# Edge counts of a graph layer: target one-hots moved from ScalarE to VectorE

### Which function is being tuned?

```python
n = x.shape[0]                                    # 1024 nodes, 16384 edges, sorted by dst
loop = jnp.arange(n, dtype=edge_index.dtype)
rows = jnp.concatenate([edge_index[0], loop])
cols = jnp.concatenate([edge_index[1], loop])
adj = jnp.zeros((n, n), dtype=jnp.float32).at[rows, cols].set(1.0)
deg = adj.sum(axis=1)
...
h = x @ W.T + b
return norm @ h
```

### What does the change do?

ScalarE's loop over the visits is gone, and ScalarE only evicts finished blocks. VectorE makes the target one-hots too: one tensor-tensor comparison per pair of chunks, of 128x256 elements, between the iota (repeated over the two chunks) and the targets (each repeated over 128 columns), ahead of the two source comparisons of that pair. VectorE's own copy of four sources into a small tile, with its waits, is gone: each comparison reads its source column from the edge table, at a place given by a register.

```diff
-                with act.Fori(start, end) as v:
...
-                    act.activation(minus_dst, edge_c[:, 1, ds(group * 4, 4)], ACT.Copy, scale=-1.0
-                                   ).then_inc(S("minus_set"), 1)
...
-                        ins = act.activation(away[:, j, :], iota_h[:, m * P:(m + 1) * P], ACT.Abs,
-                                             bias=minus_dst[:, j:j + 1])
...
-                        act.activation(onehot_d[:, pair, :], away[:, pair, :], ACT.Relu, bias=onescol[:, 0:1],
-                                       scale=-1.0).then_inc(S("onehot_d_ready"), 1)
-                start = end
-                if m >= 1:
-                    evict_block(m - 1)
+            for m in range(1, T):
+                evict_block(m - 1)
             evict_block(T - 1)
...
                             pe.wait_ge(*count("onehot_ready", v * 2 + (j // 2 + 1)))
-                            pe.wait_ge(*count("onehot_d_ready", v * 2 + (j // 2 + 1)))
...
-                    dve.wait_ge(*count("onehot_ready", v * 2))
-
-                    dve.tensor_copy(ends[:, :], edge_c[:, 0, ds(group * 4, 4)]).then_inc(S("ends_set"), 1)
-                    dve.wait_ge(*count("ends_set", v + 1))
                     for j in range(4):
                         if j % 2 == 0:
                             dve.wait_ge(*count("onehot_free", v * 2 + (j // 2 + 1)))
-                        ins = dve.tensor_scalar(onehot_s[:, j, :], iota_h[:, :], ends[:, j:j + 1],
+                            dve.tensor_tensor(onehot_d[:, j:j + 2, :],
+                                              iota_h[:, m * P:(m + 1) * P].unsqueeze(1).to_broadcast([P, 2, P]),
+                                              edge_c[:, 1, ds(group * 4 + j, 2)].unsqueeze(2).to_broadcast([P, 2, P]),
+                                              ALU.is_equal)
+                        ins = dve.tensor_scalar(onehot_s[:, j, :], iota_h[:, :], edge_c[:, 0, ds(group * 4 + j, 1)],
                                                 None, ALU.is_equal)
```

More of the change, by code:

```diff
@@ L123, in build @@
         edge_c = sb("edge_c", [P, 2, P])
-        ends = sb("ends", [P, 4])
         gmm = sb("gmm", [NG, 2])
@@ L202, in build @@
         onehot_d = B1[:, 2048:2304].bitcast(BF16).rearrange("p (j n) -> p j n", j=4)
-        away = B1[:, 2304:2560].bitcast(BF16).rearrange("p (j n) -> p j n", j=4)
-        minus_dst = B1[:, 2560:2564]
         XM = ATf[:, 0:4096].rearrange("p (c n) -> p c n", c=K)
@@ L537, in _ @@
             norm(0, 1)
-            act.wait_ge(*count("grow_ready", 1))
             def evict_block(m):
@@ L548, in evict_block @@
                 act.activation(H[:, m, :], PS[:, 4 + m % 3, :], ACT.Copy).then_inc(S("h_done0"), 1)
[L550 to L553, removed]
-                with act.Fori(start, end) as v:
-                    group = nc.s_assert_within(v + delta - SHIFT, 0, NG - 1, skip_runtime_bounds_check_because=
-                                               "the table holds only visits to groups that exist")
-                    act.wait_ge(*count("onehot_d_ready", v * 2))
-                    act.activation(minus_dst, edge_c[:, 1, ds(group * 4, 4)], ACT.Copy, scale=-1.0
-                                   ).then_inc(S("minus_set"), 1)
-                    act.wait_ge(*count("minus_set", v + 1))
-                    for j in range(4):
-                        ins = act.activation(away[:, j, :], iota_h[:, m * P:(m + 1) * P], ACT.Abs,
-                                             bias=minus_dst[:, j:j + 1])
[L564 to L569, removed]
-                        act.activation(onehot_d[:, pair, :], away[:, pair, :], ACT.Relu, bias=onescol[:, 0:1],
-                                       scale=-1.0).then_inc(S("onehot_d_ready"), 1)
-                start = end
-                if m >= 1:
-                    evict_block(m - 1)
+            for m in range(1, T):
+                evict_block(m - 1)
             evict_block(T - 1)
```

### Where does the old version spend its time?

How to read it: one execution, slowest core, us unless ns; L and a number is a source line. 1 busy time by engine, 2 the same in 40 slices (tenths; PEclk the granted TensorE clock), 3 DMA queues, 4 the chain that set the end, 5 groups by cost and what they waited for, 6 DMA issues and landing times.

```text
span 1064.5 us, 15075 instructions
## 1 busy us (share of the span) xinstructions
PE 886.5 (83%) x4395; PEld 611.6 (57%) x4404; DVE 456.0 (43%) x921; ACT 338.6 (32%) x842; POOL 304.7 (29%) x406
## 2 busy tenths in 40 slices
PE   3588898998998599589999898459999999999930
PEld 2233345777673347447777687237677677776620
DVE  4767667225649314733586233941111111111127
ACT  2578777045322121121353401111222222222223
POOL 1400000000123334510000001233555555555437
PEclk9999999999989797699999999558999999999975
DMA  9200000000044696501001002045888878887742
GB/s 280 106 1 0 0 1 1 1 1 1 1 174 182 197 356 159 197 1 40 2 1 39 1 1 90 14 167 177 291 280 275 282 283 295 277 286 255 258 182 85
DMA packets 56807, 139.43 MB, mean 131 GB/s; under 512 B 13288, under 2 KB 14136, under 8 KB 56768
## 3 DMA queue, kind: packets, MB, share of 16 engines
q1 hardware_dynamic: 45632, 126.29, 33.1%
q0 software_dynamic: 11136, 12.62, 5.1%
HBM read 129.68 MB, written 24.38 MB: 145 GB/s over the span
## 4 chain that ended last, share of the span: by engine, by line
PE 60%; DVE 11%; issue 8%; DMA 8%; ACT 6%; POOL 5%; POOLq 1%; SPq 1%; ACTq 0%; DVEq 0%
PE PS L809 13%; PE PS L1121 7%; PE PS L1138 6%; PE PS L778 5%; PE PS L839 4%; DMA XN<-tok_scratch,icur 4%; PE PS L1154 3%; PE PS L903 3%; PE PS L1003 2%; POOL chosen_scratch L483 2%; ACT B L562 2%; PE PS L892 2%; PE PS L918 1%; PE PS L893 1%; PE PS L920 1%
## 5 line engine op out<-in xcount | busy, mean ns | idle before, releaser
L1121 PEld LDWEIGHTS PS<-XN,later 128*128 128x128 f32 x1152 | 148.9, 200 | 40.0 <-issue 22.6
L1558 DVE COPY B<-PS 80x512 f32<-80x512 f32 x72 | 49.4, 686 | 263.2 <-PE PS L1138 263.2
L1121 PE MATMUL PS<-XN,later 128*128 128x80 f32 x1152 | 147.8, 283 | 2.0 <-ACT XN L710 1.6
L416 POOL TENSOR_TENSOR X<-X,BC 128x512 f32<-128x512 f32 x32 | 44.0, 1394 | 346.6 <-DMA BC<-in_L_ffn_beta_dram 198.1
L1138 PE MATMUL PS<-later,XN 128*80 128x512 f32 x288 | 136.1, 595 | 0.0
L718 ACT ACTIVATE XN<-PS,cols_sm 128x80 f32<-128x80 f32 x144 | 39.2, 323 | 238.0 <-PE PS L1121 231.6
L778 PE MATMUL PS<-ident,XN 80*128 80x80 f32 (+1 forms) x400 | 68.7, 300 | 35.0 <-DVE XN L1269 18.5
L483 POOL DMA_INDIRECT chosen_scratch<-B,iout x72 | 68.2, 947 | 81.0 <-POOL iout L479 41.6
L473 POOL DMA_INDIRECT XN<-tok_scratch,icur x72 | 71.0, 986 | 66.1 <-POOL icur L470 60.8
L778 PEld LDWEIGHTS PS<-ident,XN 80*128 80x128 f32 (+1 forms) x400 | 57.9, 207 | 44.1 <-issue 34.2
L1369 DVE TENSOR_SCALAR B<-iota_h,ends 128x1024 bf16<-128x1024 f16 x156 | 67.0, 483 | 26.2 <-PE PS L893 24.3
(11 more groups left out here) (305 smaller groups left out, 1605.9 us busy)
## 6 DMA issues: line engine op xcount, KB each, us to landing
later<-in_L_ffn_W_dram SPq DMA_DIRECT2D x144, 512.0 KB, 4.6
later<-in_L_ffn_w_dram SPq DMA_DIRECT2D x20, 512.0 KB, 7.1
W<-in_L_ffn_w_dram SPq DMA_DIRECT2D x12, 512.0 KB, 10.7
CT<-chosen_scratch SPq DMA_DIRECT2D x8, 512.0 KB, 7.7
W<-in_L_mix_w_qkv_dram SPq DMA_DIRECT2D x3, 1024.0 KB, 11.6
X<-in_x_dram SPq DMA_DIRECT2D x4, 512.0 KB, 5.2
acc_scratch<-zero_f SPq DMA_DIRECT2D x1, 2048.0 KB, 10.3
tok_scratch<-XN SPq DMA_DIRECT2D x1, 2048.0 KB, 8.5
```

Source lines behind the costliest of these rows:

```text
L416: pool.tensor_tensor(X[:, m, :], X[:, m, :], BC[:, row, :], ALU.add).then_inc(S(f"x_biased{n}"), 1)
L1121: ins = pe.matmul(PS[:, 2 + b, j * n:(j + 1) * n], EW1[u][:, k, j:HID:HJ], gt[b][:, k, :], start=(k == 0), stop=(k == K - 1), skip_group_c ...
L1558: dve.tensor_copy(Y1[u], PS[0:C, 4 + u % 2, :]).then_inc(S("ey_done1"), 1)
```

### How fast was the old version?

| | value |
|---|---|
| time, median of 3 | 1070.65 us (1069.89 to 1075.3) |
| profiled execution | 1066.4 us |
| its span | 1064.5 us |
| TensorE busy, whole span | 886.5 us (83%) |
| VectorE busy, whole span | 456.0 us (43%) |
| ScalarE busy, whole span | 338.6 us (32%) |
| TensorE busy from 65 to 140 us | 64.83 of 75 us |
| ScalarE busy from 65 to 140 us | 59.20 of 75 us |
| VectorE busy from 65 to 140 us | 51.36 of 75 us |

### What was predicted before the run?

The prediction took ScalarE to pace the counting stage, then VectorE at nearly the same size; about 3 us from paced visits and about 3 us from block refills gave +5 to +6 us: 1076 us, with 8 chances in 10 for 1066 to 1087.

### Faster or slower?

New time over old: 1.0047, so close to no change.

The change made the kernel slower by half a per cent. The median is 1078.2 us (20 runs) against 1072.3 us of the kernel before (20 runs); the ratio is 1.0047 with a 95% interval of 1.0026 to 1.0068, about +5 us (2.8 to 7.3 us). The ratio compares the fast runs as a whole, without the one of 1086.48 us after the change, and is not the quotient of the two medians.

A forecast was written before the change was run, and what follows sets the result against it.

The forecast's parts named there:

- ScalarE set the pace before: Counting stage, old kernel: ScalarE works 2.38 us of each 2.46 us visit, almost without gap, while VectorE has slack.
- The new comparison takes about 0.36 us back to back: VectorE, counting stage: each of two added 128x256 comparisons costs 0.36 us in sequence, estimated from a 425 ns f32 row.
- the way to a faster kernel that I named: Counting stage: comparison in about 0.2 us, loop's turn hidden, visit about 2.2 us, 1063 us; faster by over 0.5%: 0.20.
- The pace passes from ScalarE to VectorE: Counting stage: VectorE's comparisons, with or without a loop turn, set the visit at 2.47 to 2.63 us against 2.46.
- The turn of the loop remains: VectorE's visit: the copy and its waits go, but a loop turn priced 0.16 us stays unless the sequencer runs ahead.
- The paced visits: Counting stage: 31 of 39 visits, those not opening a block, each grow by 0.09 us, about 3 us.
- The first refill of a block: Each of eight blocks: first refill after TensorE frees a pair has an extra 0.36 us comparison ahead, about 3 us.
- Nothing outside the stage changes: After the counting stage: what follows is unchanged, and ScalarE's earlier evictions are worth nothing.

### Why was the prediction right, and where it was not?

The forecast was 1076 us, 5 to 6 us more than before, with slower by over 0.5% as the likeliest of three; measured was a ratio of 1.0047 (1.0026 to 1.0068), about +5 us, just inside the band of half a per cent. The sum was right in part by luck, because errors in its terms offset each other.

**The main cause of the outcome.** The change lets VectorE make the target one-hots, and with that a visit to a group of 512 edges becomes the round trip of a pair of buffers: VectorE fills it (1.22 us), a signal (0.05 us), TensorE multiplies it (1.04 us), and 0.19 us pass until VectorE starts on it again, 2.50 us together, against 2.46 us that ScalarE needed before. Of the 0.19 us, 0.15 us go to a register instruction that computes the address of the targets and stands behind the wait for the free pair, so that it runs only once the pair is free. With the wait put on the comparison itself, the rest of the change kept, the visit fell to 2.35 us, the counting stage from 119.46 to 115.26 us (before the change: 114.49 us), and the time to a ratio of 1.0004 (0.9976 to 1.0033). So with the address work ahead of the wait, 4.2 of the 5.0 us are gone. The new comparison is the other leg that the change put on the trip: with it left out, and the targets not counted, the stage took 107.93 us.

**ScalarE set the pace before: right.** With VectorE's copy of the sources replaced by reads by register and ScalarE's work left alone, VectorE idled 0.82 us in a visit and the stage stayed at 114.48 us.

**The new comparison takes about 0.36 us back to back: right.** Its mean is 427 ns, and the next operation starts 0.33 to 0.35 us after it. With the comparisons left out a visit took 2.16 us, 0.34 us less. So the way to a faster kernel that I named, the comparison in 0.2 us, is closed. The page "VectorE: DVE Perf Modes" of the Trainium skill, section "The TRN2 errata", gives (N + 151) / 0.96 ns for an f32 tensor-tensor addition, checked there at 512 and 2048 elements, which makes an estimate of 424 ns for 256 elements. The trace agrees at 427 ns, although the operation is a comparison and one input is 16 bits wide here.

**"The pace passes from ScalarE to VectorE", at 2.47 to 2.63 us: the visit of 2.50 us lies in that range, the mechanism failed.** VectorE's work alone does not set the pace. Its work for a pair next to another takes 1.13 us (101.25 to 102.38 us in the timeline of the kernel after), 2.26 us a visit; the trip is longer by 0.24 us. I added up the engine's busy time and did not follow the pair of buffers round. In the kernel after, the two nearly meet: VectorE's last comparison of a visit ends 0.03 us behind TensorE's last matmul of the pair. The run without the target comparisons tells them apart: VectorE's 1.72 us and a turn would have made a visit of 1.9 us, the trip makes 2.16 us, and 2.16 us it was. The run with the wait put on the comparison bears it out, because there the visit fell by the 0.15 us of address work.

**"The turn of the loop remains, for which the 0.16 us ahead of the copy is my price": a right size at the wrong place.** The row of the profile before that gave the price names VectorE's own last comparison as what ended that gap: it was the wait ahead of the copy, which the change removes. A gap of 0.16 us stands in each visit after the change too, but it is the address work behind the wait for the pair. The loop's turn is hidden: with the wait put on the comparison, VectorE starts a visit 0.03 us after TensorE's last matmul, which leaves no room for a turn. The page "Advanced Engine Details and Errata" of the Trainium skill, section "Sequencer Loop", says that the sequencer pushes engine instructions into a queue, where they wait for their semaphores, and that more of them can be read and queued while it executes a control instruction. The trace agrees for the loop's turn, and shows a limit: a register instruction behind a wait held up the comparison behind it, which started 0.19 us after the release instead of 0.03 us.

**The paced visits, 31 times 0.09 us, about 3 us: too large.** A visit grew by 0.04 us, 2.46 to 2.50 us, which even over all 31 visits is only about 1 us.

**The first refill of a block, 0.36 us: too small, and not the only term of a block's ends.** It grew by 0.49 us, 0.34 us of comparison and 0.15 us of address work; the next visit gave back 0.20 us, because before the change ScalarE had worked ahead for the first refill and was late for the second (2.70 us before, 2.50 us after). At the end of a block 0.30 us were added, which I had not seen: the second pair now comes 1.13 us after the first, while TensorE needs only 0.86 us for a pair, and before both were ready in step. For a block of five visits that is 0.49 - 0.20 + 2 x 0.04 + 0.30 = 0.67 us, and the blocks' lengths differ by 0.67 us (17.14 against 16.47 us). Over eight blocks the ends add 8 x 0.59 us, about 5 us by this estimate, where the forecast had 3 us for the refills.

**Nothing outside the stage changes: right.** The stage alone grew by 4.97 us, as much as the measured loss; what follows it took between 896 and 906 us in all the profiles, in no order that follows the stage.

### What carries over to other kernels?

Where two engines pass a few buffers to and fro, add up the round trip of one buffer, signals and address work included, and not only the busy time of each engine; the larger of the two is the one to go by (here 2.50 against 2.26 us). An operation with an operand whose place comes from a register needs the address before it can start, and if the wait stands ahead of the instruction that computes it, that work is paid after every release, here 0.15 us: let the operation itself wait. An engine that is taken out of a loop also takes along the work that it did ahead, which is seen at the loop's first and last turns.

### What did the runs show of the hardware that was not expected?

A comparison with its operand in a register-addressed column, the address computed behind the wait, started 0.18 to 0.19 us after the end of the matmul that it waited for; one with a fixed address or with its address computed ahead of the wait started after 0.03 to 0.04 us.

A tensor-tensor operation of VectorE took longer where one of GpSimd ran at the same time; no run was made to test this alone. In the kernel after, one target comparison met GpSimd's bias addition (timeline):

```profile
58.34 1.26 POOL L421 TENSOR_TENSOR H<-H,BC 128x512 f32<-128x512 f32 x1 [19.78 <-ACT H L543]
...
59.12 0.77 DVE L1336 TENSOR_TENSOR B<-iota_h,edge_c 128x256 bf16<-128x256 f16 x1 [3.33 <-PE PS L864]
```

It ended 0.29 us after GpSimd's operation did (59.89 and 59.60 us) and took 0.77 us instead of 0.42 us; block 0 to block 1 is the one stretch where the stage lost 1.0 us instead of 0.6 to 0.7 us. The other way round, the change freed a 128x128 tensor-tensor operation of the adjacency tiles. Before, ScalarE's evictions let it start while GpSimd's addition ran (timeline of the kernel before):

```profile
104.26 1.29 POOL L424 TENSOR_TENSOR H<-H,BC 128x512 f32<-128x512 f32 x1 [15.19 <-ACT H L548]
...
104.47 1.24 DVE L1352 TENSOR_TENSOR AT<-AT,ident 128x128 fp32r<-128x128 f32 x1
```

After the change it takes 0.29 us. That gain was worth nothing here, since TensorE began the next block's one-hots only at 109.33 us. The page "SBUF — State Buffer" of the Trainium skill, section "Who interferes with whom", says that a VectorE instruction with two SBUF inputs contends with a GpSimd instruction that reads SBUF. Both rows agree.
